# PT_hi copied ahead of the exponents, token-0 constants added by TensorE, side tiles dealt out anew

### Which function is being tuned?

```python
h = emb(tokens) * sqrt(192) + pe
x = layernorm(h)
q, k, v = split(x @ qkv_w.T)                          # 12 heads of 64
attn = (q @ k.T + einsum("qd,qkd->qk", q, tab_kv[iv] + tab_kh[ih])) / 8
attn = softmax(attn)
o = attn @ v + einsum("qk,qkd->qd", attn, tab_vv[iv] + tab_vh[ih])
h = h + o @ proj_w.T + proj_b
h = h + gelu(layernorm(h) @ w1 + b1) @ w2
```

### What was edited?

Three things. ScalarE's program copies `PT_hi` ahead of both pairs of exponents of an even step, and `WT`/`OT` between them; before, the first exponents stood ahead of `PT_hi` and the second ahead of `WT`/`OT`. The token-0 constants, added before by VectorE in the PSUM banks of k and v tiles, are now added by TensorE with one more matmul per accumulated region (2 columns for k, 384 for v); high and low parts of the constant lie in rows 0 and 32 of zeroed 128-row tiles. And the side tiles are dealt out to other steps.

```diff
@@ def plan
+    tail(0, ("c0", 0))
     front(0, ("x", 0))
-    tail(0, ("c0", 0), ("c0", 1))
+    tail(1, ("c0", 1))
     front(1, ("q", 0), ("q", 1))
+    tail(2, ("c0", 2))
     front(2, ("q", 2))
-    tail(2, ("c0", 2))
-    front(2, ("v", 0))
     tail(3, ("r1", 0))
-    front(3, ("a", 0), ("k", 0))
+    front(3, ("a", 0), ("a", 1), ("k", 0))
     tail(4, ("r1", 1), ("r1", 2))
-    front(4, ("a", 1), ("a", 2))
+    front(4, ("a", 2))
     tail(5, ("r1", 3))
-    front(5, ("a", 3), ("b", 0), ("b", 1))
-    tail(6, ("c1", 0))
-    front(6, ("b", 2), ("v", 1))
-    tail(7, ("c1", 1), ("c1", 2))
-    front(7, ("k", 1))
-    tail(8, ("o", 0))
-    tail(9, ("o", 1))
+    front(5, ("a", 3), ("v", 0), ("b", 0))
+    front(6, ("b", 1))
+    tail(7, ("c1", 0))
+    front(7, ("b", 2), ("k", 1))
+    tail(8, ("c1", 1), ("c1", 2))
+    front(8, ("v", 1))
     put(9, ("r0", 0))
-    put(10, ("r0", 1), ("r0", 2))
-    front(10, ("v", 2))
-    front(11, ("k", 2), ("v", 3))
-    put(11, ("r0", 3))
+    tail(9, ("o", 0))
+    put(9, ("r0", 1))
+    tail(10, ("o", 1))
+    front(10, ("k", 2))
+    front(11, ("v", 2), ("v", 3))
+    put(11, ("r0", 2), ("r0", 3))
@@ ScalarE, batch
                 for s, tl in enumerate(steps):
+                    behind(b, s, TURN, move_pt)
                     if s % 2 == 0:
                         exps(b, s)
-                    behind(b, s, TURN, move_pt)
+                    behind(b, s, WEIGH, move_ot)
                     if s % 2 == 0:
                         exps(b, s + 1)
-                    behind(b, s, WEIGH, move_ot)
@@ evacuate, k tiles
-                    if kind == "k":
-                        eng.wait_ge(t0_added["k"], b.at(TILES["k"], j + 1))
...
-                if kind == "k":
-                    first = whole[:, :, 0]
-                    eng.tensor_scalar(first, first, key_t0s[:, 0:1], None, ALU.add).then_inc(t0_added["k"], 1)
@@ evacuate, v tiles
-                    if t == 0:
-                        eng.wait_ge(t0_added["v"], b.at(2, j + 1))
...
-                if t == 0:
-
-                    v0 = whole_v[0:1]
-                    eng.tensor_tensor(v0, v0, val_t0s[0:1, :].unsqueeze(1).to_broadcast([1, 6, DH]),
-                                      ALU.add).then_inc(t0_added["v"], 1)
@@ VectorE, once at the start
+            for t in (key_t0, val_t0, at_0):
+                dve.memset(t[:].bitcast(F32), 0.0).then_inc(t0_cleared, 1)
...
@@ TensorE, project
+                    if n == len(terms) - 1:
+                        for part, stays, moves in more:
+                            mm(part, stays, moves, start=False, stop=False)
@@ TensorE, fill
+                        more = [(G[:, r * S:r * S + 2], key_t0[:], at_0[:, 0:2])] if kind == "k" else ()
+                        ins = project(G[:, r * S:r * S + S], False, slice(0, S), w_qkv, slice(n0, n0 + 128), more)
...
+                    more = [(G[:, 0:6 * DH], at_0[:], val_t0[:])] if t0 == 0 else ()
+                    ins = project(G[:, 0:6 * DH], True, slice(t0, t0 + 128), w_qkv, slice(n0, n0 + 6 * DH), more)
```

More of the change, by code:

```diff
@@ L174, in high_low, with build @@
     return eng.tensor_tensor(low, whole, high.bitcast(F32), ALU.subtract)
-def build(nc, tok, etab, pe, qkw, proj_w, proj_b, key_a, key_b, key_t0, val_rel, val_t0, key_hot, val_hot,
+def build(nc, tok, etab, pe, qkw, proj_w, proj_b, key_a, key_b, val_rel, t0_in, key_hot, val_hot,
           ident_in, w1_in, b1_in, w2_in, out):
@@ L194, in build @@
         unused = sb("unused", [128, 1])
+        ones = sb("ones", [128, 1])
         wa_hi = sb("wa_hi", [DA, 3 * H * DH], F32R)
@@ L207, in build @@
         in_low = sb("in_low", [128, 1])
[L208 to L211, removed]
+        key_t0 = sb("key_t0", [128, 128], F32R)
+        val_t0 = sb("val_t0", [128, HALF * DH], F32R)
+        at_0 = sb("at_0", [128, 128], F32R)
         b1_sb = sb("b1_sb", [128, HID // 128])
@@ L235, in build @@
             pe_sb = sb_early("pe_sb", [128, TC, D])
+            t0_sb = sb_early("t0_sb", [1, 2, 2, DH])
+            t0_sum = sb_early("t0_sum", [1, 2, DH])
         raw = [raw_sb[:, c * CHUNK:c * CHUNK + CHUNK] for c in range(6)]
@@ L307, in build @@
         moved_hi = {kind: sem("moved_hi_" + kind) for kind in ("x", "q", "k", "v")}
-        t0_added = {kind: sem("t0_added_" + kind) for kind in ("k", "v")}
+        t0_cleared = sem("t0_cleared")
+        t0_high = sem("t0_high")
         front_dma = sem("front_dma")
@@ L376, in build @@
                              beside_last[-G_BANKS:])
-        last_c0, last_rel, last_out = last_tail[:3], last_tail[3:8], last_tail[8:]
+        last_c0, last_rel, last_out = last_tail[:3], last_tail[3:9], last_tail[9:]
         def x_bank(b):
@@ L417, in _ @@
                                  src).then_inc(ld_rel, 16)
-                sp.dma_start(key_t0_sb[r, :], key_t0).then_inc(ld_t0, 16)
-            sp.dma_start(val_t0_sb[:], val_t0.rearrange("(o a) d -> o a d", o=1)).then_inc(ld_t0, 16)
+            sp.dma_start(t0_sb[:], t0_in.rearrange("(o t) a d -> o t a d", o=1)).then_inc(ld_t0, 16)
             for n in range(4):
@@ L510, in _ @@
             pool.wait_ge(hot_placed, 2 * TC)
-            pool.wait_ge(low_set, 4)
+            pool.wait_ge(low_set, 5)
             for j in range(THIRDS):
@@ L789, in _ @@
             dve.memset(eps_sb[:], EPS).then_inc(eps_set, 1)
+            dve.memset(ones[:], 1.0).then_inc(low_set, 1)
+            for t in (key_t0, val_t0, at_0):
+                dve.memset(t[:].bitcast(F32), 0.0).then_inc(t0_cleared, 1)
             for r, low in ((0, 0.0), (REL, 1.0), (2 * REL, 0.0), (3 * REL, 1.0)):
@@ L898, in _ @@
                 if step == 1:
[L899 to L902, removed]
+                    dve.wait_ge(ld_t0, 16)
+                    dve.tensor_tensor(t0_sum[:], t0_sb[:, :, 0, :], t0_sb[:, :, 1, :], ALU.add).then_inc(t0_ready, 1)
+                    dve.wait_ge(t0_ready, 1)
+                    dve.wait_ge(t0_cleared, 3)
+                    each = (key_t0[:].rearrange("p (e d) -> p e d", d=DH), val_t0[:].rearrange("p (e d) -> p e d", d=DH))
+                    for n, t0 in enumerate(each):
+                        dve.tensor_copy(t0[0:1], t0_sum[:, n:n + 1, :].to_broadcast([1, t0.shape[1], DH])).then_inc(t0_high, 1)
+                    dve.tensor_copy(at_0[0:1, 0:1], ones[0:1, 0:1]).then_inc(t0_high, 1)
+                    dve.tensor_copy(at_0[REL:REL + 1, 0:1], ones[REL:REL + 1, 0:1]).then_inc(t0_high, 1)
+                    dve.wait_ge(t0_high, 4)
+                    for n, t0 in enumerate(each):
+                        high_low(dve, t0[REL:REL + 1], t0_sum[:, n:n + 1, :].to_broadcast([1, t0.shape[1], DH]),
+                                 t0[0:1]).then_inc(t0_ready, 1)
                 side(tl)
@@ L994, in turn_x, with project @@
                 return ins
-            def project(out_t, x_stays, xs, w, ws):
+            def project(out_t, x_stays, xs, w, ws, more=()):
                 wah, wal, wbh, wbl = (part[:, ws] for part in w)
@@ L1083, in fill @@
                         pe_.wait_ge(raw_lo, 2 if kind == "q" else 4)
+                        if kind == "k":
+                            pe_.wait_ge(t0_ready, 3)
                     for r in range(2):
                         n0 = (0 if kind == "q" else H * DH) + (2 * j + r) * 128
-                        ins = project(G[:, r * S:r * S + S], False, slice(0, S), w_qkv, slice(n0, n0 + 128))
+                        more = [(G[:, r * S:r * S + 2], key_t0[:], at_0[:, 0:2])] if kind == "k" else ()
+                        ins = project(G[:, r * S:r * S + S], False, slice(0, S), w_qkv, slice(n0, n0 + 128), more)
                 elif kind == "v":
@@ L1091, in fill @@
                     t0 = (j // 2) * 128
-                    ins = project(G[:, 0:6 * DH], True, slice(t0, t0 + 128), w_qkv, slice(n0, n0 + 6 * DH))
+                    more = [(G[:, 0:6 * DH], at_0[:], val_t0[:])] if t0 == 0 else ()
+                    ins = project(G[:, 0:6 * DH], True, slice(t0, t0 + 128), w_qkv, slice(n0, n0 + 6 * DH), more)
                 elif kind == "a":
@@ L1274 @@
         "key_b": np.concatenate([key_rel[ROWS:NGRP, :SIDE], key_rel[NGRP + 1:, :SIDE]]).transpose(2, 0, 1),
-        "key_t0": np.stack([a["tab_kv"][0], a["tab_kh"][0]], axis=1),
         "val_rel": val_rel.transpose(1, 0, 2).reshape(REL, -1),
-        "val_t0": np.stack([a["tab_vv"][0], a["tab_vh"][0]]),
+        "t0": np.stack([np.stack([a["tab_kv"][0], a["tab_kh"][0]]), np.stack([a["tab_vv"][0], a["tab_vh"][0]])]),
         "key_hot": hot[order].T,
```

### What does the profiler show before the change?

How to read it: one execution, slowest core, us unless ns; L and a number is a source line. 1 busy time by engine, 2 the same in 40 slices (tenths; PEclk the granted TensorE clock), 3 DMA queues, 4 the chain that set the end, 5 groups by cost and what they waited for, 6 DMA issues and landing times.

```text
span 642.2 us, 12532 instructions
## 1 busy us (share of the span) xinstructions
PE 538.8 (84%) x4432; PEld 502.0 (78%) x4432; DVE 382.8 (60%) x941; ACT 335.5 (52%) x926; POOL 184.1 (29%) x177
## 2 busy tenths in 40 slices
PE   4777987898798869888888788977897779789997
PEld 4776877887698758877788677966897768679997
DVE  5744467665765566666665656667665766763221
ACT  4365765564546445663665546564654554634331
POOL 4607134222431341224221441225122534100000
PEclk9978977988897898899789969997978886779999
DMA  9441110020001100110002000300030200000001
GB/s 211 77 83 55 27 23 2 3 44 7 2 2 28 23 6 2 26 25 2 1 6 46 3 4 2 50 2 1 1 47 4 86 2 2 2 1 12 26 26 37
DMA packets 14177, 16.13 MB, mean 25 GB/s; under 512 B 7581, under 2 KB 11876, under 8 KB 13892
## 3 DMA queue, kind: packets, MB, share of 16 engines
q1 hardware_dynamic: 13962, 15.17, 11.8%
q10 hardware_dynamic: 144, 0.07, 0.0%
HBM read 7.36 MB, written 2.36 MB: 15 GB/s over the span
## 4 chain that ended last, share of the span: by engine, by line
PE 35%; DVE 26%; ACT 20%; issue 11%; SPq 4%; POOL 2%; DMA 1%; DVEq 1%; ACTq 1%; POOLq 0%
ACT P L687 9%; PE bank L1003 9%; DVE OT L653 8%; PE bank L1187 5%; PE bank L1127 5%; DVE negmax L848 4%; PE bank L1058 4%; ACT PT_hi L696 4%; PE bank L1022 3%; PE bank L1032 3%; DVE PT_lo L174 3%; PE bank L1045 2%; ACT WT L703 2%; DVE V_lo L174 2%; DVE WT L174 2%
## 5 line engine op out<-in xcount | busy, mean ns | idle before, releaser
L521 POOL TENSOR_TENSOR P<-P,rden 128x512 f32<-128x512 f32 x96 | 98.5, 1042 | 340.4 <-DVE rden L853 340.4
L687 ACT ACTIVATE P<-bank,negmax 128x256 f32<-128x256 f32 x192 | 89.6, 477 | 114.2 <-DVE negmax L848 114.2
L1032 PE MATMUL bank<-ident,P 128*128 128x128 f32 x384 | 68.5, 306 | 51.7 <-DVE PT_lo L174 48.1
L1032 PEld LDWEIGHTS bank<-ident,P 128*128 128x128 f32 x384 | 46.0, 152 | 66.1 <-issue 55.4
L174 DVE TENSOR_TENSOR PT_lo<-bank,PT_hi 128x512 fp32r<-128x512 f32 x96 | 65.6, 684 | 50.4 <-ACT PT_hi L696 49.4
L653 DVE TENSOR_TENSOR OT<-bank,OT 64x225 f32<-64x225 f32 (+2 forms) x224 | 84.5, 377 | 4.6 <-PE bank L1052 0.3
L848 DVE TENSOR_REDUCE negmax<-bank 128x2 f32<-128x512 f32 x96 | 61.6, 683 | 26.7 <-PE bank L1022 26.4
L1045 PE MATMUL bank<-PT_hi,V_hi 128*128 128x256 f32 x192 | 68.0, 354 | 10.0 <-ACT OT L705 7.6
L1058 PE MATMUL bank<-q_hi,key_hi 128*34 128x90 f32 (+3 forms) x272 | 62.4, 253 | 4.8 <-DVE k_lo L174 3.9
L1058 PE MATMUL bank<-q_lo,key_hi 128*34 128x90 f32 (+3 forms) x272 | 62.4, 253 | 0.0
L1003 PE MATMUL bank<-x_hi,wa_hi 128*128 128x256 f32 x192 | 59.1, 317 | 3.7 <-DVE x_lo L174 2.9
(11 more groups left out here) (101 smaller groups left out, 1300.2 us busy)
## 6 DMA issues: line engine op xcount, KB each, us to landing
rel_whole<-rel_stage SPq DMA_DIRECT2D x32, 96.0 KB, 3.4
rel_whole<-rel_stage SPq DMA_DIRECT2D x32, 90.0 KB, 2.9
out<-OT SPq DMA_DIRECT2D x8, 192.0 KB, 1.9
raw_sb<-in_qkw SPq DMA_DIRECT2D x3, 384.0 KB, 8.0
raw_sb<-in_qkw SPq DMA_DIRECT2D x6, 192.0 KB, 7.9
val_raw<-in_val_rel SPq DMA_DIRECT2D x3, 264.0 KB, 5.5
pw_sb<-in_proj_w SPq DMA_DIRECT2D x1, 576.0 KB, 4.2
rel_whole<-in_w SPq DMA_DIRECT2D x1, 576.0 KB, 4.5
```

Source lines behind the costliest of these rows:

```text
L521: pool.tensor_tensor(P[h % 3][:], P[h % 3][:], rden[:, h % 4, :].unsqueeze(2).to_broadcast([128, TC, S]), ALU.mult).then_inc(probs_scaled, 1)
L687: ins = act.activation(P[h % 3][:, t, :], score_bank[h % 2][:, t * S:t * S + S], ACT.Exp, bias=negmax[:, h % 4, t:t + 1], accum_out=den[:, ...
L1032: ins = pe_.transpose(pt_bank[:, k * S + t * 128:k * S + t * 128 + 128], P[h % 3][:, t, k * 128:k * 128 + 128], ident[:])
```

### How fast was the old version?

| what | before |
|---|---|
| median of three runs | 640.14 us |
| the profiled execution, its own time | 644.05 us |
| its span in the profile | 642.2 us |
| busy TensorE / VectorE / ScalarE / GpSimd | 538.8 / 382.8 / 335.5 / 184.1 us |
| granted clock of TensorE, mean of the span | 0.891 |
| attention of one batch in the middle (243 to 308 us) | 65 us: TensorE 55.9, VectorE 43.1, ScalarE 35.1 busy, clock 0.92 |
| the next one (308 to 374 us) | 66 us: TensorE 57.0, VectorE 42.0, ScalarE 34.6 busy, clock 0.87 |
| the feed-forward part (571 to 642 us) | 71 us: TensorE 66.2 busy, clock 0.95 |
| VectorE's adds of the key constant, L600 | 24 of 0.227 us (median); ScalarE's `k_hi` waited 46.1 us for them |
| VectorE's adds of the value constant, L623 | 16 of 0.554 us (median); ScalarE's `V_hi` waited 22.2 us for them |

### Did it help?

Run time went down by 9.9%.

The kernel takes 577.37 us after the change (median of four runs, 576.48 to 578.92) against 641.01 us for the kernel before beside it: a ratio of 0.9011, 95% interval 0.8973 to 0.9049.

A forecast was written before the change was run, and what follows sets the result against it. It took TensorE, the fullest engine in the attention, to be held by waits, not work, the largest being `turn_p` for `PT_lo`. Terms: 32 + 5 + 6 - 8 - 10 = 25 us saved, so 615 us, range 594 to 634.

The forecast's parts named there:

- its mechanism: Attention, even steps: `PT_hi` stands behind row maximum and first exponents; in front, about 1 us per step leaves `turn_p`'s path.
- 32 us of TensorE's waits for `PT_lo`: Attention, `turn_p` waiting for the single `pt_bank`: two thirds of 48.1 us in 32 waits go, 32 us.
- 5 of `OT`: TensorE's waits for `OT` in the attention: most of 7.6 us go, 5 us.
- 6 of `hn`: TensorE's waits for `hn`: half of 12.6 us go, 6 us, because a c0 tile now goes ahead of x.
- 10 us as coming back: Some waits return elsewhere, since exponents come later: about 10 us.
- the clock: Attention batches: granted clock 0.87 to 0.92 against 0.95 in dense feed-forward; fewer pauses may lift it, no microseconds given.
- +8 us for the added matmuls: TensorE gets 48 tiny matmuls and 16 of 384 columns: 15.6 us at mean times, taken as 8 when pipelined.
- mostly hidden: VectorE loses 24 adds of 0.227 us and 16 of 0.554, 14 us in the chain, most of that hidden already.
- to hide what remains of the waits: Side tiles moved into the thin even steps hide what remains after `PT_hi` goes in front; no separate size.
- way to the other side: Waits only move, to late exponents and fuller odd steps; added matmuls cost 15.6 us: 655 us; chance of slower 0.11.

### Why was the prediction right in its mechanism and wrong in size?

**The main cause is ScalarE's order.** The new order alone (`PT_hi` ahead of both pairs of exponents, `WT`/`OT` between them) brings the kernel from 642 to 584.8 us (ratio 0.911, where the whole change has 0.901); put back alone into the changed kernel, the old order brings it to 619.5 us. The single bank of turned probabilities is free for the next `turn_p` only when VectorE has made `PT_lo`, and that waits for `PT_hi`. Before, `PT_hi` began 1.6 us after its bank was full in a step that the trace shows in the middle of the run, behind a row maximum and two exponents that nobody needed soon; after, 0.03 us. TensorE's waits for `PT_lo` fell from 48.1 to 13.7 us (15.4 with the order alone). The order moves two copies at once; that `PT_hi` is the main one is read from the waits (those for `OT` were only 7.6 us) and not tested by itself.

**The waits were sized well in sum, in part by luck.** The prediction took 32 us of TensorE's waits for `PT_lo`, 5 of `OT` and 6 of `hn` as gone and 10 us as coming back, 33 us net. Gone are 34.4, 7.1 and 5.8; back came about 19 us (`rel` 6.9, `q_lo` 4.8, `x_lo` 4.0, constants of the values 3.4), nearly twice the forecast, and 8.4 us of waits for `k_lo` went that it had not counted: two misses that nearly cancel, and about 37 us net. In all, TensorE's idle time fell by 40.3 us, from 103.4 to 63.1.

**The step that failed is the clock, which was named and left out of the sum.** It said that fewer pauses might lift the granted clock, and gave that no microseconds; with +8 us for the added matmuls it expected TensorE's busy time to rise. It fell by 24.8 us, from 538.8 to 514.0. With the constants back on VectorE the same tiles take 505.1 us, so the added matmuls cost about 8.9 us (8 were forecast), and the same work as before takes 33.7 us less. Mean clock: 0.891 before, 0.946 there. That the clock is what did it can be worked out: in stretches of 1 us, each stretch's busy time weighted by its share at the lower level, TensorE was busy at the lower level for some 127 us before and 54 there. The trace has the same 12 matmuls at 3.79 us and, at the full clock, at 2.11; at that ratio 73 us less of slow work give back an estimated 32 us. An estimate of this term was possible beforehand: with two levels, 1.2 and 2.4 GHz, a mean of 0.891 over 642.2 us means 0.109 / 0.5 x 642.2 = 140 us at the lower level, in which a TensorE that is busy throughout loses half, 70 us, as an upper bound. After the change the same estimate is 0.056 / 0.5 x 577.1 = 65 us at the lower level.

What TensorE did before its clock fell shows in stretches of 3 us of the kernel before (bounds, length, TensorE busy, matmuls, clock, DMA share, GB/s):

```profile
279.00:282.00 3.00, 3.00 (x31) 1.00 0.41 66
282.00:285.00 3.00, 1.55 (x10) 1.00 0.00 0
285.00:288.00 3.00, 1.71 (x12) 0.98 0.00 0
288.00:291.00 3.00, 3.00 (x11) 0.50 0.00 0
291.00:294.00 3.00, 3.00 (x33) 0.95 0.03 5
```

and in the same steps of the kernel after:

```profile
263.00:266.00 3.00, 2.90 (x24) 1.00 0.00 0
266.00:269.00 3.00, 3.00 (x32) 1.00 0.02 5
269.00:272.00 3.00, 3.00 (x25) 1.00 0.00 0
```

In the first, two stretches about half idle are followed by a fully busy one at 0.50, that is 1.2 GHz, in which 11 matmuls are begun. In the second there is no such pause and no fall. Filling that pause of the kernel before with matmuls that nobody reads took the 12 matmuls behind it from 3.79 to 2.11 us. The Trainium skill says in "TensorE: Matmul & The Clock Gate", section "What's actually happening", that the slow level is the default and activity lifts it; these rows agree (0.50 behind the half-idle stretches, 0.95 in the stretch after it). So a wait of TensorE at this place cost its own length and then part of the work behind it. Over the whole change 40.3 us of idle time went and about 33 us of slow matmuls with them; that each drop follows such pauses was tested at this place alone.

**VectorE's adds of the token-0 constants were judged mostly hidden, and that was wrong for the kernel before, right for the kernel after.** Moved to TensorE alone they brought 603.4 us, 39 us of gain; but put back into the changed kernel they brought 575.1, no loss. Why the two gains do not add up is shown in part: 57, 39 and 15 us of the three parts alone would be 111. Moving the adds and moving `PT_hi` shorten the same wait: TensorE's waits for `PT_lo` are 48.1 us before, 15.4 with the order alone, 23.3 with the constants alone and 13.7 with the whole change, so the second part finds most of it gone. VectorE's standing still until ScalarE has copied `k_hi` does not settle it: it fell from 17.9 to 3.5 us with the constants alone, but is 32.0 us in the whole change, where no add is left. The chain of waits does not settle it either: TensorE's share of it rises with the constants (35% before, 55% with them alone, 36% with the order alone), and the kernels with 39% (constants on VectorE) and 65% (the whole change) differ by under 1% in time.

**The new dealing** was to hide what remains of the waits. Alone it took 627.1 us with TensorE's idle time unchanged (101.8 against 103.4 us); its gain of 2% is TensorE's busy time, at a mean clock of 0.936 in place of 0.891. With the order it is worth some 10 us (584.8 against 575.1, with the constants on VectorE in both). The whole change without the dealing was not run. Half of the waits for `hn` (the normalised rows that an x tile turns) were to go because a c0 tile stands ahead of x: they went from 12.6 to 10.6 us by the dealing alone and to 6.8 by the whole change, so the dealing was only part of that.

**The prediction's way to the other side** (waits only move, and the matmuls cost 15.6 us: 655 us) did not come about: of some 56 us of waits that went, about 19 came back.

### What carries over to other kernels?

Where a shared bank or buffer is given back by a copy on an in-order engine, put that copy ahead of work whose result is needed later. When TensorE's mean clock is below 1, work out from it the time at the lower level and put a term for it into the sum: here the waits that went took slow work with them. Do not read an engine's share of the chain of waits as what a part of a change is worth. And test parts by taking each out of the finished change, not only by adding each to the old kernel: a part worth 39 us alone was worth nothing here behind another.

### What did the runs show of the hardware that was not expected?

- A change that left TensorE's idle time as it was (the dealing alone, 103.4 to 101.8 us) still cut the busy time for the same matmuls from 538.8 to 522.0 us, as the mean clock rose from 0.891 to 0.936. So idle time in all does not set the clock. With the dealing the waits for `PT_lo` are more and shorter (40 of 0.9 us on average, in place of 32 of 1.5); whether their length or their place matters is not shown.
- The matmul of 2 columns that adds the key constant is far from free. The rows around one in a middle batch of the kernel after, where it stands between matmuls of 256 columns:

```profile
256.11 0.28 PE L1009 MATMUL bank<-x_hi,wb_hi 128*128 128x256 f32 x1
256.24 0.17 PE L1008 MATMUL bank<-at,key_t 128*128 128x2 f32 x1
256.26 0.36 PE L1009 MATMUL bank<-x_hi,wb_lo 128*128 128x256 f32 x1
256.46 0.28 PE L1009 MATMUL bank<-x_hi,wa_hi 128*128 128x256 f32 x1
```

The next matmul starts 0.02 us behind it, but the one after that 0.20 us later, where its neighbours start 0.12 us apart: about 0.1 us for 2 columns. The added matmuls of 384 columns start 0.17 us apart, like their neighbours; 48 of the one and 16 of the other come to an estimated 8 us.
